# Second-layer key bias: added by VectorE to finished scores in PSUM, in place of identity products on TensorE

## The diff under test

The bias products leave TensorE. Two VectorE additions per sequence, each over two of the four banks (128x1024, in place), add the float32 bias once `less_max` has ended, and `exp` of layer 1 waits for them. The bias has a buffer of its own, `bias_f`, no longer split, and no longer laid over `fft_in`. The bias of the rest bank stays on TensorE. All stage orders are new; of them the part around the second attention of sequence 0 in the loop is shown, and the start.

```diff
@@ memory
-        bias_f = fft_in[:].rearrange("p n k d -> p (n k d)").rearrange("p (j g t) -> p j g t", j=NJ, g=G)
-        bias_hi = sb1("bias_hi", [P, NJ, G, T], F32R)
-        bias_lo = sb1("bias_lo", [P, NJ, G, T], F32R)
+        bias_f = sb1("bias_f", [P, NJ, G, T])
@@ first_pass: the loads
+            run("load_x", n, 0)
+            run("tables", n)
+            run("loads", n)
+            run("load_x", n, 1)
...
-            run("load_x", n, 0)
-            run("loads", n)
-            run("load_x", n, 1)
-            run("values_out", n, 0)
-            run("tables", n)
@@ one_pass: from the maxima of sequence 0, layer 1, to its value sums
             run("by_query", t, 0, 1, 1)
+            run("maxima", t, 0, 1, 1)
             run("rows_by", t, 0, 1)
             run("turn_max", t, 0, 1)
-            run("key_bias", t, 0)
-            run("by_key_rest", t, 0, 1)
-            run("turn", t, "t1", 1)
+            run("max_turned", t, 0, 1)
+            run("add_x", t, 0, 1)
             run("by_key", t, 0, 1)
             run("less_max", t, 0, 1)
-            run("maxima", t, 0, 1, 0)
-            run("queries_lo", t, 0, 1, 0)
-            run("queries_lo", t, 0, 1, 1)
+            run("stats", t, 1, 1)
+            run("by_key_rest", t, 0, 1)
+            run("norm", t, 1, 1)
+            run("turn", t, "t1", 1)
+            run("key_bias", t, 0, 0)
+            run("turned", t, "t1", 1)
+            run("bias_x", t, 1, 1)
+            run("exp", t, 0, 1, 0)
+            run("key_bias", t, 0, 1)
             run("rows_by", t, 1, 1)
+            run("exp", t, 0, 1, 1)
+            run("add_x", t, 1, 1)
             run("keys", n, 0)
+            run("keys_hi", n, 0)
+            run("stats", t, 2, 1)
             run("sums", t, 0, 1, 0, 0)
@@ SyncE, tables
                 sp.wait_ge(sem("line_out"), 16)
                 line = bias_line.tensor
-                sp.wait_ge(sem("fft_done"), 1)
@@ GpSimd, bias_x
                 if s == 0:
+                    pool.wait_ge(sem("rows_scaled"), 2)
@@ ScalarE, bias and exp
-                act.activation(bias_hi[:], bias_f, ACT.Copy).then_inc(sem("bias_hi_ready"), 1)
-                act.activation(rest_hi[:], rest_f[:], ACT.Copy).then_inc(sem("bias_hi_ready"), 1)
+                act.activation(rest_hi[:], rest_f[:], ACT.Copy).then_inc(sem("rest_hi_ready"), 1)
...
-                act.wait_ge(sem(f"sc_done{u}"), num(t, 2, l + 1))
+                if l == 0:
+                    act.wait_ge(sem(f"sc_done{u}"), num(t, 2, l + 1))
+                else:
+                    act.wait_ge(sem(f"biased{u}"), num(t, 2, n + 1))
@@ VectorE
-                dve.tensor_tensor(bias_lo[:], bias_f, bias_hi[:], ALU.subtract).then_inc(sem("bias_lo_ready"), 1)
...
+            def key_bias(t, u, n):
+
+                dve.wait_ge(sem(f"sc_done{u}"), num(t, 2, 2))
+                half = sc[:, 2 * n:2 * n + 2].rearrange("p j n -> p (j n)")
+                dve.tensor_tensor(half, half, bias_f[:, 2 * n:2 * n + 2].rearrange("p j g t -> p (j g t)"), ALU.add).then_inc(sem(f"biased{u}"), 1)
@@ TensorE
-            def key_bias(t, u):
-
-                pe.wait_ge(sem("bias_lo_ready"), 2)
-                clear("scores")
-                for j in range(NJ):
-                    for b_ in (bias_hi, bias_lo):
-                        pe.matmul(sc[:, j], ident_r[:], b_[:, j].rearrange("p g t -> p (g t)"), start=b_ is bias_hi, stop=False)
-                hold("scores", f"pr_ready{u}", t, 4, 4)
...
-                            pe.matmul(sc[:, j, g * T:(g + 1) * T], k_, q_, start=l == 0 and g == 0 and n == 0, stop=False)
+                            pe.matmul(sc[:, j, g * T:(g + 1) * T], k_, q_, start=g == 0 and n == 0, stop=False)
```

More of the change, by code:

```diff
@@ L304, in first_pass @@
         def first_pass(run, n):
+            run("load_x", n, 0)
+            run("tables", n)
+            run("loads", n)
+            run("load_x", n, 1)
+            run("stats", n, 0, 0)
+            run("rstd", n, 0, 0)
+            run("norm_start", n, 0)
+            run("bias_x", n, 0, 0)
+            run("turn_start", n, 0)
+            run("stats", n, 0, 1)
+            run("turned_start", n, 0)
+            run("keys", n, 0)
             run("keys_hi", n, 0)
-            run("keys", n, 0)
@@ L308, in first_pass @@
-            run("values", n, 0)
-            run("turn_start", n, 0)
+            run("keys_lo", n, 0)
             run("queries", n, 0, 0)
-            run("stats", n, 0, 0)
-            run("norm_start", n, 0)
+            run("queries_hi", n, 0, 0, 0)
+            run("queries_hi", n, 0, 0, 1)
             run("keys", n, 1)
[L314 to L318, removed]
@@ L334, in first_pass @@
[L334 to L346, removed]
@@ L347, in first_pass @@
[L347 to L368, removed]
+            run("keys_hi", n, 1)
+            run("spread_rest", n, 0, 0)
+            run("keys_lo", n, 1)
+            run("spread", n, 0, 1)
+            run("values", n, 0)
+            run("value_rows", n, 0)
@@ new lines, in first_pass @@
+            run("by_query", n, 0, 0, 0)
+            run("bias_x", n, 0, 1)
+            run("values_out", n, 0)
+            run("rstd", n, 0, 1)
+            run("maxima", n, 0, 0, 0)
+            run("values", n, 1)
+            run("norm_start", n, 1)
+            run("spread_rest", n, 0, 1)
+            run("by_query", n, 0, 0, 1)
+            run("turn_start", n, 1)
+            run("maxima", n, 0, 0, 1)
+            run("turn_max", n, 0, 0)
+            run("value_rows", n, 1)
+            run("max_turned", n, 0, 0)
@@ new lines, in first_pass @@
+            run("by_key", n, 0, 0)
+            run("turned_start", n, 1)
+            run("less_max", n, 0, 0)
+            run("exp", n, 0, 0, 0)
+            run("queries", n, 1, 0)
+            run("exp", n, 0, 0, 1)
+            run("queries_hi", n, 1, 0, 0)
+            run("queries_hi", n, 1, 0, 1)
+            run("by_key_rest", n, 0, 0)
+            run("exp_rest", n, 0, 0)
+            run("sums", n, 0, 0, 0, 0)
+            run("sums", n, 0, 0, 0, 1)
+            run("by_query", n, 1, 0, 0)
@@ L371, in first_pass @@
             run("queries_lo", n, 1, 0, 1)
-            run("divide", n, 0, 0, 0)
+            run("sums", n, 0, 0, 1, 1)
+            run("by_query", n, 1, 0, 1)
             run("divide", n, 0, 0, 1)
+            run("turn", n, "a0", 0)
             run("maxima", n, 1, 0, 1)
+            run("rows_by", n, 0, 0)
+            run("turn_max", n, 1, 0)
             run("add_x", n, 0, 0)
+            run("by_key", n, 1, 0)
+            run("less_max", n, 1, 0)
             run("stats", n, 1, 0)
+            run("rstd", n, 1, 0)
+            run("by_key_rest", n, 1, 0)
             run("norm", n, 1, 0)
+            run("turn", n, "t1", 0)
+            run("spread", n, 1, 0)
+            run("sums", n, 1, 0, 0, 0)
+            run("spread", n, 1, 1)
+            run("bias_x", n, 1, 0)
+            run("rows_by", n, 1, 0)
             run("add_x", n, 1, 0)
[L379 to L382, removed]
+            run("sums", n, 1, 0, 1, 0)
+            run("spread_rest", n, 1, 1)
             run("stats", n, 2, 0)
[L384 to L387, removed]
+            run("sums", n, 1, 0, 0, 1)
+            run("rstd", n, 2, 0)
+            run("norm", n, 2, 0)
+            run("spread_rest", n, 1, 0)
+            run("divide", n, 1, 0, 0)
+            run("divide", n, 1, 0, 1)
+            run("bias", n)
             run("turned", n, "a0", 0)
             run("max_turned", n, 1, 0)
-            run("turned", n, "t1", 0)
             run("exp", n, 1, 0, 0)
@@ L393, in first_pass, with one_pass @@
             run("exp_rest", n, 1, 0)
-            run("norm", n, 2, 0)
-            run("divide", n, 1, 0, 0)
-            run("bias", n)
+            run("turned", n, "t1", 0)
             run("turned", n, "t2", 0)
             run("queries_hi", n, 0, 1, 0)
-            run("divide", n, 1, 0, 1)
+            run("rstd", n, 1, 1)
+        def one_pass(run, t, n):
             run("load_x", n, 0)
             run("loads", n)
+            run("values_out", t, 1)
             run("load_x", n, 1)
-            run("values_out", n, 0)
-            run("tables", n)
-        def one_pass(run, t, n):
             run("sums", t, 1, 0, 1, 1)
@@ L411, in one_pass @@
             run("queries", t, 0, 1)
+            run("queries_hi", t, 0, 1, 1)
             run("by_query", t, 0, 1, 0)
             run("turn", t, "a0", 1)
+            run("turned", t, "a0", 1)
+            run("maxima", t, 0, 1, 0)
+            run("queries_lo", t, 0, 1, 0)
             run("query_bias", t, 0, 1)
+            run("queries_lo", t, 0, 1, 1)
             run("by_query", t, 0, 1, 1)
+            run("maxima", t, 0, 1, 1)
             run("rows_by", t, 0, 1)
             run("turn_max", t, 0, 1)
-            run("key_bias", t, 0)
@@ L429, in one_pass @@
             run("sums", t, 0, 1, 0, 1)
+            run("norm", t, 2, 1)
+            run("spread", n, 0, 0)
```

(327 more changed lines are left out.)

261 lines of the change are left out of this document (20 added, 241 removed).

## The program it belongs to

```python
# 16 heads of 16; q from x (256 rows), k and v from the context (77 rows)
bias = transpose(rel_bias[buckets], (2, 0, 1))[None]      # heads x 256 x 77
scores = einsum('bhtd,bhsd->bhts', q, k) + bias
weights = softmax(scores, axis=-1)
attn = einsum('bhts,bhsd->bhtd', weights, v)
return attn @ wo
```

## The kernel as it stood

| | before |
|---|---|
| median of 3 runs | 1813.11 us (1813.04 to 1815.15) |
| profiled execution, span | 1812.8 us |
| PE busy over the span | 1651.2 us (91%) |
| DVE busy | 1089.7 us (60%) |
| ACT busy | 755.8 us (42%) |
| POOL busy | 733.4 us (40%) |
| 165 to 270 us, in the loop | PE 99.23, DVE 64.36, ACT 33.09, POOL 38.86 us of 105; granted clock 0.98 |
| 20 to 80 us, start and first pass | PE 47.03, DVE 26.80 us of 60 |
| 1300 to 1380 us, last pass and change to part two | PE 47.77, DVE 58.40 us of 80 |
| 1400 to 1800 us, experts | PE 397.97 us of 400 |

### Its profile

How to read it: one execution, slowest core, us unless ns; L and a number is a source line. 1 busy time by engine, 2 the same in 40 slices (tenths; PEclk the granted TensorE clock), 3 DMA queues, 4 the chain that set the end, 5 groups by cost and what they waited for, 6 DMA issues and landing times.

```text
span 1812.8 us, 42025 instructions
## 1 busy us (share of the span) xinstructions
PE 1651.2 (91%) x13982; PEld 1461.1 (81%) x13983; DVE 1089.7 (60%) x2839; ACT 755.8 (42%) x1323; POOL 733.4 (40%) x1001
## 2 busy tenths in 40 slices
PE   5798999989899998989999898998839999999996
PEld 3687878778787877878787787877729999999996
DVE  2455666565666656566665656665586666666663
ACT  1332333333333333333333333333256777777674
POOL 3134333342433334243333424333244555455454
PEclk9999999989999998999999899999969999999999
DMA  3311101110110111011011101104064555555553
GB/s 118 76 29 30 39 18 39 27 45 18 42 39 17 39 27 45 17 43 39 17 39 27 45 15 44 39 17 128 18 184 74 87 87 84 84 87 84 84 87 47
DMA packets 173692, 96.45 MB, mean 53 GB/s; under 512 B 103008, under 2 KB 167392, under 8 KB 173664
## 3 DMA queue, kind: packets, MB, share of 16 engines
q1 hardware_dynamic: 147072, 60.62, 13.7%
q0 software_dynamic: 26592, 35.47, 11.8%
HBM read 44.51 MB, written 46.50 MB: 50 GB/s over the span
## 4 chain that ended last, share of the span: by engine, by line
PE 58%; issue 18%; POOL 13%; DVE 5%; ACT 3%; DMA 1%; SPq 0%; POOLq 0%; DVEq 0%; ACTq 0%
PE bank L1576 24%; PE scores L1576 11%; POOL sorted_rows L1109 4%; PE bank L1766 4%; PE scores L1766 3%; PE bank L1632 3%; PE scores L1723 3%; POOL rstd L1048 2%; POOL x L1057 2%; PE scores L1710 2%; PE bank L1816 2%; ACT routed L1224 1%; PE scores L1748 1%; DVE xn L1359 1%; PE scores L1691 1%
## 5 line engine op out<-in xcount | busy, mean ns | idle before, releaser
L1128 POOL DMA_INDIRECT out<-y,ids x142 | 222.9, 1569 | 235.3 <-ACT y L1260 155.3
L1186 ACT ACTIVATE turned_x<-bank 128x512 f32<-128x512 f32 x160 | 95.6, 597 | 371.3 <-PE bank L1632 371.3
L1387 DVE TENSOR_REDUCE mx<-scores 128x16 f32<-128x1232 f32 x128 | 183.6, 1434 | 74.5 <-PE scores L1691 66.5
L1576 PE MATMUL bank<-w,turned_x 128*128 128x256 f32 x768 | 201.4, 408 | 11.2 <-ACT turned_x L1186 10.4
L1547 DVE SCALAR_TENSOR_TENSOR h<-scores,relu 128x512 f32<-128x512 f32 x142 | 98.1, 691 | 163.2 <-ACT relu L1253 160.2
L1048 POOL TENSOR_TENSOR rstd<-var,half_power 128x2 f32<-128x2 f32 x96 | 67.8, 706 | 314.5 <-DVE var L1343 314.2
L1109 POOL DMA_INDIRECT sorted_rows<-routed,place x128 | 132.5, 1035 | 109.8 <-ACT routed L1224 43.7
L1576 PEld LDWEIGHTS bank<-w,turned_x 128*128 128x128 f32 x768 | 146.2, 200 | 35.1 <-ACT turned_x L1186 12.6
L1576 PE MATMUL scores<-xt_hi,own_hi 128*128 128x256 f32 x568 | 162.3, 286 | 7.2 <-DVE xt_lo L1534 7.2
L1576 PE MATMUL bank<-down_hi,ht_hi 128*128 x568 | 166.3, 293 | 1.0 <-ACT y L1260 1.0
L1576 PE MATMUL scores<-xt_hi,own_lo 128*128 128x256 f32 x568 | 162.0, 285 | 0.0
(11 more groups left out here) (215 smaller groups left out, 4094.6 us busy)
## 6 DMA issues: line engine op xcount, KB each, us to landing
xe<-sorted_rows SPq DMA_DIRECT2D x71, 257.0 KB
x_new<-x_rows SPq DMA_DIRECT2D x32, 256.0 KB, 2.7
out<-x_end SPq DMA_DIRECT2D x32, 256.0 KB
raw<-w_up_t SPq DMA_DIRECT2D x8, 512.0 KB, 6.3
raw<-w_down_t SPq DMA_DIRECT2D x8, 512.0 KB, 5.7
ctx<-ctx_t SPq DMA_DIRECT2D x32, 77.0 KB
vb<-v_rows SPq DMA_DIRECT2D x64, 38.5 KB
sorted_rows<-zero_rows SPq DMA_DIRECT2D x9, 257.0 KB, 5.7
```

What stands on the lines that cost most here:

```text
L1128: pool.indirect_dma_start(out=acc, out_offset=bass.IndirectOffsetOnAxis(ap=ids[j % RING][:, b:b + 1], axis=0), in_=y[j % RING][:, b], in_o ...
L1186: act.activation(turned_x[u][:].rearrange("p k t -> p (k t)"), bankA[:], ACT.Copy).then_inc(sem(f"t_ready{u}"), 1)
L1387: dve.tensor_reduce(mx[u][:, g, :, 0:2 * NC], sc[:, 0:NJ, 0:NC * PK].rearrange("p j (h s) -> p j h s", s=S), AX.X, ALU.max).then_inc(sem(f ...
L1576: last = pe.matmul(dst, w_, m, start=n == 0, stop=n == len(pairs) - 1)
```

## Measured

Run time went up by 2.8%.

The changed kernel takes 1865.21 us (median of 4 runs, 1863.97 to 1867.81) against 1813.84 us for the kernel before beside it: ratio 1.0279, 95% interval 1.0264 to 1.0295. It is 51 us slower where 43 us less were forecast, and lies 65 us above the top of the range.

What follows compares the result with a forecast made beforehand. The prediction took TensorE to set the pace of the loop: 1813 us, less 60 for bias products removed, plus 12 for uncovered waits and 5 at the start, gave 1770 us, range 1745 to 1800 us.

Steps and rivals of the forecast that it cites:

- That TensorE sets the pace of the loop: In the loop of stage passes TensorE is busy 99.23 of 105 us, and the chain of waits runs mostly over its work.
- Up to 60 us leave with the products, 12 come back.: Loop: 32 blocks' bias products at 1.86 us leave TensorE, up to 60 us; uncovered waits give 12 us back.
- The adds' own cost.: VectorE gets 64 adds of 128x1024, estimated at 1.3 us each, 83 us in all; its load goes to roughly three quarters.
- 0.8 us a pass of wait left uncovered, 12 us in all.: Loop: turn `t1` is followed at once by the product needing its copy; 0.8 us over 15 passes, 12 us lost.
- 5 us at the start, for the bias transfers ahead of the context load.: Start: 12 bias transfers at about 0.45 us an issue delay the first keys by some 5 us.
- The strongest way to the other side: Rival: VectorE sets the pace, 83 us of adds replace the 60 us, ending at 1841 us; slower by over 0.2%: 0.09.

## Looking back

### Why the prediction was wrong

The main cause of the 51 us lost is not the bias. The new orders put the last norm of sequence 1, whose rows the router reads, too late: its root on GpSimd behind two row sends and a key spread, the norm itself on VectorE behind a query part and a division, and on ScalarE the weighing that still reads its buffer behind a query copy. TensorE waits 2.0 us for it in each pass, and then works at half clock for 7 to 10 us. With these three stages moved ahead and nothing else, the changed kernel took 1788.65 us instead of 1865.21; with the root alone moved back by about 2.7 us the kernel before took 1853.77 us instead of 1816.54.

- **That TensorE sets the pace of the loop** held. It is idle for 5.17 us of a pass before and 8.18 us after.
- **Up to 60 us leave with the products, 12 come back.** For the exchange by itself this net gain of 48 us was nearly right. In the new orders 1908.41 us with products stand against 1865.21 us with adds, and with the norm early 1828.32 against 1788.65 us: 43 and 40 us. With the norm early, TensorE idles 5.98 us a pass with the adds and 4.86 us with the products: a part of what is taken out comes back as wait.
- **The adds' own cost.** An estimate of 1.3 us from a 128x512 add at 688 ns stood against 1.224 us measured; VectorE went from 62 to 67% busy between 200 and 1200 us, not to three quarters.
- **0.8 us a pass of wait left uncovered, 12 us in all.** This is the step that failed. For the place it spoke of it was nearly right: at the turn `t1`, which follows the scores with the bias, TensorE now waits 0.65 us for the norm and 0.69 us for the copy, where it waited 0.26 us, 1.1 us more. But it stood for all new waits of a pass, and it was worked out from the order around the bias alone. Idle rose by 3.0 us a pass (42 us in 14 passes), most of it the 2.0 us for the router's norm elsewhere in the pass, and the sum had no term for the clock, which took 39 us more.
- **5 us at the start, for the bias transfers ahead of the context load.** The mechanism was right and the size too small: 9.9 us later at the first gate product, 8.3 us by the run that put the transfers behind the loads. The 12 transfers held SyncE for 15.3 us, up to 4.27 us each, where 0.45 us each from other transfers was assumed. The trace of the kernel before already showed them at about 15 us (46.6 to 61.5 us), only behind the first loads.
- **The strongest way to the other side** was named as VectorE setting the pace, 1841 us. The side was right, which was luck, as the mechanism was not: at 63% of the span VectorE is no bottleneck, and with every add gone and the products back in the new orders the kernel was slower still, 1908.41 us. What VectorE did was to hold back one short stage by its place in the order.
- The adds put into the old orders cost 93 us (1907.99 against 1814.90 us), by the trace largely because 2.36 us of adds stood ahead of the small statistics that GpSimd's key spreads wait for. So the adds need new orders, and new orders were also what lost the gain.
- With the norm early the changed kernel took 1788.65 us, 26 us less than the kernel before. In 14 passes of the loop it is 44 us faster, close to what was forecast for the exchange; 9.9 us at the start and 9 us in the last pass and behind it take part of that back.

What stays open: the 7.5 us of the last pass and behind it were not tried; which of the three moves gains how much in the new orders was not tried either; and no run changed the clock and the waits apart from each other. What speaks for the clock's part by itself is the kernel before, where passes with the same waits took 82.7 us with 10.2 us at half clock and 78.3 us without.

### What to carry to other kernels

When a diff reorders every engine, the changed operation can be the smaller half of the forecast (here 40 us, against 77 us for three stages moved in the order): follow each short producer (a root, a statistic, a norm) from engine to engine through the new orders, and compare its place with that of its consumer on TensorE. On a kernel whose TensorE is over 90% busy, count a new wait in the loop at more than its length, because the granted clock can drop behind it: here 0.95 us more idle made a pass 2.5 us longer, and 2.2 us less made it 5.5 us shorter. If a pass got longer than its work, look at the clock by stretches before blaming the operation that was moved. And where transfers are moved, take their cost from the trace of the kernel before, at these very transfers.

### What the runs showed of the hardware

- The clock can fall behind waits that are all short. With gaps of 0.60, 1.09 and 0.47 us within 7 us the kernel before kept full clock in three passes of four; in the fourth the clock fell to half behind the same 0.60 and 1.09 us, so these waits alone do not decide it. With 0.52, 1.18 and 0.84 us (root moved back) it fell in each pass, for 3.4 to 6.8 us, and with 2.02 and 0.78 us (changed kernel) in each pass for 7 to 10 us.
- VectorE's norm of 2 x 256 columns from and to SBUF took 0.78 us while GpSimd sent rows, 1.50 us beside a part of GpSimd's tensor operations and 2.66 us wholly beside them, while the GpSimd operations nearly kept their times (0.52, 0.71 and 1.25 us in the changed kernel). The Trainium skill, GPSIMD Engine Reference, section 1. Specifications, says that GpSimd shares its SBUF interfaces with VectorE, with contention where VectorE runs in a two-port mode or reads two inputs from SBUF. The trace agrees in that the norm is slower only beside GpSimd's tensor operations; VectorE pays nearly all of it here, and no row tells the mode of the norm. A part of the norm's lateness was that.
- The 12 bias transfers, all of many short overlapping rows of one small table, held the issuing engine for 15.3 us (30.40 to 45.65 us), single ones for up to 4.27 us. The first four took 0.34 to 0.48 us each, like the other transfers at the start, the fifth 4.27 us, the next four 0.38 to 0.45 us, and the last three 3.74, 2.52 and 1.07 us.
